# The identity added to the first batch's weight diagonals on VectorE in place of GpSimd, in a quantised residual adapter stack

**Profiler page.** The page is one execution under the profiler, slowest core; times in us unless marked ns, Lnnn a source line. Parts: engine busy times, 40 slices in busy tenths (PEclk is TensorE's granted clock), DMA queues, the critical chain, the costliest instruction groups (busy, mean ns, idle before and its releaser), DMA issues.

```text
span 484.6 us, 8214 instructions
## 1 busy us (share of the span) xinstructions
PE 465.8 (96%) x3184; PEld 426.1 (88%) x3184; DVE 418.6 (86%) x480; ACT 359.5 (74%) x384; POOL 45.2 (9%) x46
## 2 busy tenths in 40 slices
PE   3999769999999999999999999999999999999997
PEld 3969669899898989899998989899999989899995
DVE  3999999988999899989999899989999899989120
ACT  5989968679787879679787879679787879676011
POOL 1054001200003000200002000200002000100000
PEclk9999979999999999999999999999999999999999
DMA  7997314712236113712326113712336123702002
GB/s 276 402 415 243 131 34 148 292 45 103 90 95 284 43 60 131 276 60 103 106 91 268 44 62 127 287 49 103 118 93 254 43 73 116 289 5 87 1 1 87
DMA packets 17830, 67.07 MB, mean 138 GB/s; under 512 B 2576, under 2 KB 5904, under 8 KB 13712
## 3 DMA queue, kind: packets, MB, share of 16 engines
q1 hardware_dynamic: 17808, 66.81, 37.7%
HBM read 56.84 MB, written 9.96 MB: 138 GB/s over the span
## 4 chain that ended last, share of the span: by engine, by line
PE 83%; DVE 8%; ACT 4%; DMA 2%; issue 1%; POOL 0%; DVEq 0%; SPq 0%; ACTq 0%
PE x_bank L598 45%; PE acc L623 32%; DVE y L460 4%; PE x_bank L611 3%; PE acc L635 2%; PE acc L633 2%; DVE uq L448 1%; ACT tq L329 1%; DMA ua<-w2t 1%; DMA xin<-x 1%; DVE x L473 1%; DVE uq L466 1%; ACT mask L344 1%; DVE tq L439 1%; ACT w2h L400 1%
## 5 line engine op out<-in xcount | busy, mean ns | idle before, releaser
L598 PEld LDWEIGHTS x_bank<-x,w1b 128*128 128x128 f32 x2048 | 234.4, 194 | 8.1 <-issue 4.4
L598 PE MATMUL x_bank<-x,w1b 128*128 128x128 f32 x2048 | 235.8, 277 | 4.0 <-DVE x L473 4.0
L329 ACT ACTIVATE tq<-xin,magic,rdelta 128x1024 f32<-128x1024 f32 x128 | 157.0, 1234 | 3.7 <-DMA xin<-x 3.4
L344 ACT ACTIVATE mask<-absx,negtop 128x1024 bf16<-128x1024 f32 x112 | 128.5, 1147 | 40.8 <-DVE y L460 40.1
L460 DVE COPY_PREDICATED y<-mask,uq 128x1024 f32<-128x1024 int16 x112 | 150.7, 1346 | 0.1
L439 DVE TENSOR_SCALAR tq<-tq,par 128x1024 f32<-128x1024 f32 x128 | 98.5, 769 | 8.5 <-ACT tq L329 4.8
L448 DVE TENSOR_SCALAR uq<-tq,ylow,yhigh 128x1024 f32<-128x1024 f32 x112 | 92.5, 826 | 1.1 <-issue 0.9
L623 PE MATMUL acc<-w2h,x2h 128*128 128x512 f32 x256 | 80.9, 393 | 3.3 <-DVE x2l L479 3.3
L623 PE MATMUL acc<-w2h,x2l 128*128 128x512 f32 x256 | 79.9, 389 | 0.0
L623 PE MATMUL acc<-w2l,x2h 128*128 128x512 f32 x256 | 79.1, 390 | 0.0
L295 POOL TENSOR_TENSOR w1b<-w1b,eye 128x256 f32<-128x256 f32 x32 | 34.6, 1083 | 370.9 <-DMA w1b<-w 370.9
(11 more groups left out here) (56 smaller groups left out, 219.3 us busy)
## 6 DMA issues: line engine op xcount, KB each, us to landing
w1b<-w SPq DMA_DIRECT2D x32, 1024.0 KB, 6.7
xin<-x SPq DMA_DIRECT2D x16, 512.0 KB, 3.7
out<-outb SPq DMA_DIRECT2D x14, 512.0 KB, 2.8
w1b<-w2n SPq DMA_DIRECT2D x4, 1024.0 KB, 10.8
ring<-w2t SPq DMA_DIRECT2D x6, 512.0 KB, 6.3
ua<-e_dram SPq DMA_DIRECT2D x16, 128.0 KB, 2.5
ua<-w2t SPq DMA_DIRECT2D x2, 512.0 KB, 7.2
va<-la SPq DMA_DIRECT2D x8, 128.0 KB, 2.7
```

The lines of the kernel that those rows point to most:

```text
L329: nc.scalar.activation(tq[:, n % TQ, :], flat(xin, c % UN), ACT.Identity, bias=magic[:, 0:1], scale=rdelta[:, g:g + 1]).then_inc(t_ready, 1)
L344: nc.scalar.activation(mask[:, n % MK, :], absx[:, :], ACT.Relu, bias=negtop[:, g:g + 1], scale=1.0).then_inc(mask_ready, 1)
L598: last = nc.tensor.matmul(x2_bank[2 * t + i][:, o % HALF * P:(o % HALF + 1) * P], w1b[:, o, at:at + P], x1[:, t, k, :], start=(o % HALF == ...
```

**Starting point.**

| | before |
|---|---|
| time, median of 3 runs | 485.09 us (484.99 to 485.19) |
| the profiled execution's own time | 486.4 us |
| its span in the profile | 484.6 us |
| PE busy | 465.8 us (96%) |
| DVE busy | 418.6 us (86%) |
| ACT busy | 359.5 us (74%) |
| POOL busy | 45.2 us (9%) |
| chain that ended last | PE 83%, DVE 8%, ACT 4%, DMA 2% |

**Reference program.**

```python
x = x + _L0_cond_ref(x, thresholds, deltas, zeropoints)   # quantised to one of 8 groups by |x|
x = x + einsum('bsi,boi->bso', x, weight[itok_B_3_7])     # W1, 1024 x 1024 for each batch
x = x + einsum('bsi,oi->bso', x, W) \
      + 0.5 * (x @ lora_A[itok_B_0_2]) @ lora_B_w.T       # W2, shared, and rank 32
x = x + (x @ B[itok_B_3_7].T) @ A[itok_B_3_7].T           # rank 16
```

**Modification.** The twelve additions of the prologue (four on W1, eight on W2) leave GpSimd's list. VectorE does them in its steps 7 to 14, each behind a wait for the piece's DMA, between `value(n)` and what follows it in the step. Steps 7 to 10 hold one of W1 and one of W2 each, steps 11 to 14 one of W2. GpSimd keeps the additions on W1 for the later batches.

```diff
-            def w2_diagonal(k):
-                pool.wait_ge(stage_in[k % ST], 16 * (k // ST + 1))
-                diag = stage[k % ST][:, k * P:(k + 1) * P]
-                nc.gpsimd.tensor_tensor(diag, diag, eye[:, :], ALU.add).then_inc(w2_diag, 1)
...
-            for j in range(PAIRS):
-                w1_diagonal(0, j)
-                w2_diagonal(j)
-            for k in range(PAIRS, KT):
-                w2_diagonal(k)
...
+        DVE_DIAG1, DVE_DIAG2 = (7, 8, 9, 10), (7, 8, 9, 10, 11, 12, 13, 14)
...
+            def diagonals(n):
+
+                if n in DVE_DIAG1:
+                    j = DVE_DIAG1.index(n)
+                    dve.wait_ge(w1_in[j], 16)
+                    diag = w1b[:, 2 * j:2 * j + 2, 0:P]
+                    nc.vector.tensor_tensor(diag, diag, eye[:, :].unsqueeze(1).to_broadcast([P, 2, P]), ALU.add) \
+                        .then_inc(w1_ready, 1)
+                if n in DVE_DIAG2:
+                    k = DVE_DIAG2.index(n)
+                    dve.wait_ge(stage_in[k % ST], 16 * (k // ST + 1))
+                    diag = stage[k % ST][:, k * P:(k + 1) * P]
+                    nc.vector.tensor_tensor(diag, diag, eye[:, :], ALU.add).then_inc(w2_diag, 1)
...
                 if n < STEPS:
                     value(n)
+                diagonals(n)
                 if not ends_unit and 2 <= n < STEPS + 2:
                     await_selection(n - 2)
```

**After the run.** Slower: a run takes 0.84% more time than it did.

The changed kernel takes 489.37 us (median of 4 runs, 489.12 to 490.99) against 485.14 us before: 4.2 us more, a ratio of 1.0084 with a 95% interval of 1.0059 to 1.0110. The profiled execution took 489.23 us, its span is 487.5 us.

The account below looks back on a forecast made before the run. VectorE was taken to bound the prologue, setting TensorE's start through the second `x1`. Delay 3.6 + 1.4 + 1.65 - 1.6 - 0.3 = about 4.8 us gave 489.9 us, range 487.4 to 492.2.

Parts of the forecast that it names:

- VectorE's second `x1` sets TensorE's start: Prologue: VectorE has almost no idle time, so any gain or loss before the second `x1` reaches the kernel's end.
- The stalls of steps 7 and 8: VectorE waits for W2 pieces landing at 27.3 and 31.1 us; step 8 goes on near 31.4, 4.9 us late.
- the additions and the wait of step 9: VectorE's step 9, before the first `x1`: 0.65 us of additions and about 0.4 us of waiting.
- the relief from GpSimd's quiet: VectorE's clamps and selects run shorter without GpSimd adding: 2.3 us back up to the first `x1`, some 0.9 after.
- the wait at the reload: Step 11: VectorE meets the reload, itself delayed like the first `x1`, about 1.4 us too early.
- The additions of steps 10 to 14: VectorE after the first `x1`: 0.65 us and four times 0.25 us, entered as 1.65 us.
- its remaining 0.3: Taken off the sum after the first `x1`: 0.7 us from vanishing ScalarE waits, 0.3 being left for the rest.
- The rival: Pieces usable much earlier, waits vanish, 3.2 us relief pays about 3.6 of additions: about 485.3 us; within 0.2%: 0.05.
- TensorE's clock: TensorE's stalls change before the second product, which may move its clock a little either way; no size given.

**Why the prediction was right in size, and which terms of its sum were off.**

**The main cause.** The kernel is 4.2 us slower because VectorE, which has almost no slack in the prologue, stands in its list at twelve waits for DMA pieces, and at five of them the piece has not landed: 2.48, 0.84, 0.56 and 0.23 us in steps 7 to 9, and 0.70 us at the first piece of W2 that comes into a buffer loaded a second time (the reload). With the waits in place and no addition anywhere the kernel took 489.7 us, as long as the changed one (489.4); with the same additions one step later, where 0.7 us of waits are left, it took 486.0, like the kernel before (ratio 1.0004, interval 0.9981 to 1.0026).

**VectorE's second `x1` sets TensorE's start.** The forecast said that whatever VectorE gains or loses ahead of it reaches the end. Here that held for the loss: the second `x1` came 3.95 us later, the timed difference is 4.2, and all that follows the start of the second batch is equally long. For gains it did not hold in general (below).

**The stalls of steps 7 and 8.** The forecast read them from the times at which GpSimd's additions were released: pieces usable at 27.3 and 31.1 us, the clamp of step 8 going on near 31.4. It went on at 31.17. GpSimd's list was a record of when the pieces land, as it had nothing else to wait for. The first `x1` was put 3.6 us late; it was finished at 39.56 in place of 35.81, 3.75 us late. There two misses nearly cancelled: the losses (the stalls up to the clamp of step 8, and the additions and the wait of step 9) came to 5.5 us and not 5.95, and the relief from GpSimd's quiet was 1.8 us and not 2.3; the rows of the kernel before that were drawn out up to the first `x1` add up to 1.8.

**The terms that were mis-sized.** From the first `x1` on the forecast added 1.4 us for the wait at the reload and 1.65 for additions, and took off 1.9 for all relief: 1.15 us more of delay, 4.8 in all. It was 0.2 more, 3.95 in all. The wait at the reload was 0.70 us: the reload took 4.4 us from issue to landing, where in the trace of the kernel before it took 5.2. The additions of steps 10 to 14 took 1.35 us from start to start (0.21 for one of 128x128, where the forecast took 0.25, though half of the 0.40 it started from is 0.20). The relief was right in total and wrong in its parts: 1.6 us from VectorE rows that ran shorter, of which it had 0.9, and 0.24 from ScalarE, of which it had 0.7 (its remaining 0.3 stood for the rest); the trace of the kernel before has one wait of VectorE for ScalarE there, of 0.52 us. With the measured sizes the sum closes: 3.75 + 0.70 + 1.35 - 1.60 - 0.24 = 3.96. So the 489.9 us came near the measured 489.4 with the right mechanism, and partly by luck in the sizes.

**What the terms are worth one by one.** A sum that closes for one kernel does not say what leaving out a term gives back. The additions, about 3.0 us from start to start, cost nothing that could be found: left out with the waits kept, the waits at the landings grew from 4.8 to 6.7 us, and VectorE's wait for `x2h` (the high part of the W1 result, which ScalarE splits off) from 0.3 to 0.9. And the quiet of GpSimd was worth little by itself: with no additions on any engine VectorE was 3.8 us ahead by step 13 (0.45 of it from before the first piece) and gave it all back in two waits of 3.18 and 1.23 us for `x2h`, with the second `x1` begun at 65.80 us as before and the kernel at 484.8 us. In that trace the floor is ScalarE, which was busy without a gap from the splitting of the reloaded piece on, and the start of this chain hung on a landing that came 1.9 us later than in the kernel before; how much the relief is worth with an equal landing stays open. Relief does count once the waits have made VectorE the later of the two: waits with GpSimd adding took 490.9 us, waits with GpSimd quiet 489.7.

**The rival.** The forecast named as the strongest way to no loss that the pieces are usable when VectorE comes to them. In this kernel they are not. Where they nearly are, with the additions one step later, the time was 486.0 us, close to the 485.3 that the forecast gave for that case (its own terms, 3.6 us of additions less 3.2 of relief, make 485.5).

**TensorE's clock.** The forecast let it move either way, and the slow stretch fell on another product. In the kernel before the second W1 product took 17.30 us (granted clock 0.82 from 67 to 84 us), the first 14.45; in the changed kernel the first took 17.25 (0.79 from 36 to 52 us), the second 14.53. Both levels, 1.2 and 2.4 GHz, are in these means. In the changed kernel the slow product was off the path: behind it TensorE waited for VectorE again, 1.05 us between products with W2, 3.80 before the second W1 product and 1.61 at the start of the second batch. And with the additions one step later and behind the select the first product was quick, 14.45 us, and the kernel took 489.0 all the same. In the trace of the kernel before the slow product was on the path, with no wait at the start of the second batch; the third `x1` was written by 97.7 us and TensorE came to it at 98.96. That execution took 486.4 us and the timed ones 485.1, so the traces differ by 2.9 us at the start of the second batch where the timed runs differ by 4.2. The kernel with no additions shows the same start without the slow product: its second product also began at 67.16 us, took 14.53, and the second batch began at 97.94 us, after a wait of 1.60 us for VectorE. Against that the changed kernel is 3.94 us later, which is VectorE's 3.95. The page "TensorE: Matmul & The Clock Gate" of the Trainium skill, section "HAM oscillation — how this bites in real kernels", puts such slow stretches down to idle gaps of TensorE; here gaps of 3.75 us (kernel before) and 3.36 us (changed kernel) were followed by the slow product, and one of 3.80 us in the changed kernel was not.

**GpSimd beside VectorE.** The Trainium skill, page "SBUF — State Buffer", section "Who interferes with whom", says that the two share a pair of ports, and that `tensor_scalar` in its faster modes and instructions with two SBUF inputs contend for it. The traces agree: a clamp took 1.23 us beside GpSimd's addition and 0.81 without, the writing of `x1` 1.75 and 1.22. With GpSimd's additions left out altogether, and the same DMA transfers, the same rows took 0.81 and 1.22 us.

**What to carry to other kernels.**

An engine that stands idle is the cheap place for a wait on a DMA; moving the wait to a busy engine with an ordered list makes everything behind it wait too, and here a wait of 2.5 us came with an addition of 0.4. Before moving such work, read from the idle engine's rows when its inputs land and put the work into the busy engine's list behind that time, but ahead of the instruction that waits for whoever needs the result: one step too early cost 3.4 us here, and a few instructions too late (behind the select, where the addition stood behind a split that itself waits for ScalarE) cost 3 us. Freed time on an engine is worth only what separates it from the next chain, so leave out the suspected load altogether once and see where the gain stops.

**What the runs showed of the hardware.**

In the two kernels the same addition is 2.2 to 2.7 times as fast on VectorE as on GpSimd (0.42 us against 0.93 to 1.14 for 128x256, 0.29 against 0.69 at best for 128x128), and GpSimd's 128x128 took up to 2.00 us while VectorE was busy beside it. Where VectorE was made to stand at the same waits, GpSimd's additions were shorter, 0.73 us at best for 128x256 and 0.46 for 128x128: this points to a lengthening that goes both ways. This was not what decided the time. From start to start a 128x128 addition took VectorE only 0.21 us, less than its 0.29 in the rows, as each begins before the one ahead of it has ended.
